# A sequence mixer and a mixture of experts on eight cores: items between statistics, norms and transposes, scatters and expert pieces spread out, halo rows first

## What was changed

Halo rows are loaded, normed and transposed ahead of the first tiles. The schedule of the first rows has three tables instead of two, so that statistics, norms and transposes of a pair of tiles come after different items. The 32 table scatters are issued two at a time with weight tiles 8 to 23 of the up projection instead of together ahead of tile 8, and the read of the table moves from pair 30 to pair 52. The conversions of expert weights are laid out anew (4 + 17 + 21 instead of 4 + 15 + 3 + 18 + 2). The first block's six pieces are issued one per two row tiles in the second half of the down projection instead of together at its start.

```diff
@@ -32,8 +32,8 @@
 NAB = 3
 NP = NI // 2
 NCONV = (NE - 1) * NPC
-CONV_A = 15
-CONV_U = 18
+CONV_A = 17
+CONV_U = 21
 KB = 1024
 SCRATCH = 4096
 RUN = 8192
@@ -316,16 +316,16 @@
 
 
         def st_a(tile):
-            return tile + 1 if tile < 4 else tile + 2
-
-        ST_H = 5
+            return tile + 2
+
+        ST_H = 1
         ST_B = NT + 1
 
 
         def pb0_a(t):
-            return t if t < 4 else t + 1
-
-        PB0_H = 4
+            return t + 1
+
+        PB0_H = 0
         PB0_B = NT + 1
         PB1_B = NT
         PB0_R = PB0_B + NT
@@ -338,8 +338,9 @@
             return PB0_R + (2 + 2 * j if j < NB - 1 else 2 * NB - 1)
 
 
-        STATS = {1: [4, 5], 2: [6], 3: [7], 4: [8, 9], 5: [10], 6: [11], 8: [12, 13], 9: [14], 10: [15]}
-        LEAD = {1: [4], 2: [5], 3: [6, 7], 4: [8], 5: [9], 6: [10, 11], 8: [12], 9: [13], 10: [14, 15]}
+        STATS = {0: [4, 5], 1: [6, 7], 4: [8, 9], 5: [10, 11], 8: [12, 13], 9: [14, 15]}
+        NORM = {1: [4, 5], 2: [6, 7], 5: [8, 9], 6: [10, 11], 9: [12, 13], 10: [14, 15]}
+        LEAD = {2: [4, 5], 3: [6, 7], 6: [8, 9], 7: [10, 11], 10: [12, 13], 11: [14, 15]}
         first = [items.index((0, c)) for c in range(NC)]
 
 
@@ -375,14 +376,13 @@
                 ins.then_inc(p_t1, 1)
 
             t.wait_ge(g_c, 2)
-            for tile in range(4):
-                transposes_a(tile)
             t.wait_ge(a_lh, 1)
-            t.wait_ge(v_t0, PB0_H)
             for k in range(KD):
                 ins = t.transpose(pb[0][0:128, k * 4:k * 4 + 3],
                                   hln[0:3, k * 128:(k + 1) * 128], ident[0:3, 0:3])
             ins.then_inc(p_t0, 1)
+            for tile in range(4):
+                transposes_a(tile)
 
 
             for i, (f, c) in enumerate(items):
@@ -693,31 +693,26 @@
                 taps(i)
 
             v.wait_ge(g_c, 3)
+            v.wait_ge(s_hx, 16)
+            row_stats(halo, 3, 0)
+            row_aggr(3, 0, 8)
             stats_a(0)
+            out0(PB0_H, rows3(xlh, KD, 3),
+                 pb[0][:, 0:KD * 4].rearrange("p (k c) -> p k c", k=KD)[:, :, 0:3])
             stats_a(1)
             stats_a(2)
             out0_rows(pb0_a(0), xT, 0)
             stats_a(3)
-            out0_rows(pb0_a(1), xT, 1)
-            v.wait_ge(s_hx, 16)
-            row_stats(halo, 3, 4)
-            row_aggr(3, 4, 8)
-            out0_rows(pb0_a(2), xT, 2)
-            out0_rows(pb0_a(3), xT, 3)
-            out0(PB0_H, rows3(xlh, KD, 3),
-                 pb[0][:, 0:KD * 4].rearrange("p (k c) -> p k c", k=KD)[:, :, 0:3])
+            for tile in range(1, 4):
+                out0_rows(pb0_a(tile), xT, tile)
             v.wait_ge(s_cs, 16 * 3)
             v.wait_ge(a_lh, 1)
             for i in range(12):
                 item_a(i)
-                if i == 3:
-                    for tile in LEAD[i]:
-                        out0_rows(pb0_a(tile), xT, tile)
-                for tile in STATS.get(i + 1, []):
+                for tile in STATS.get(i, []):
                     stats_a(tile)
-                if i != 3:
-                    for tile in LEAD.get(i, []):
-                        out0_rows(pb0_a(tile), xT, tile)
+                for tile in LEAD.get(i, []):
+                    out0_rows(pb0_a(tile), xT, tile)
             for i in range(12, NI):
                 item_a(i)
             h_out(NI - 1)
@@ -935,27 +930,20 @@
             a.dma_start(cw[:], cw_h).then_inc(s_cs, 16)
             a.dma_start(cb[:], cb_h).then_inc(s_cs, 16)
             a.dma_start(dd[:], dd_h).then_inc(s_cs, 16)
-            norm_a(0)
-            norm_a(1)
-            out1_rows(0, xT, 0)
-            norm_a(2)
-            out1_rows(1, xT, 1)
-            norm_a(3)
-            out1_rows(2, xT, 2)
             a.wait_ge(g_st, ST_H)
             norm_rows(hln[0:3, :], halo[0:3, :], 3, 8).then_inc(a_lh, 1)
+            norm_a(0)
+            for tile in range(1, 4):
+                norm_a(tile)
+                out1_rows(tile - 1, xT, tile - 1)
             out1_rows(3, xT, 3)
             a.wait_ge(s_cs, 16 * 3)
             for i in range(12):
                 item_a(i)
-                if i == 3:
-                    for tile in LEAD[i]:
-                        out1_rows(tile, xT, tile)
-                for tile in STATS.get(i + 1, []):
+                for tile in NORM.get(i, []):
                     norm_a(tile)
-                if i != 3:
-                    for tile in LEAD.get(i, []):
-                        out1_rows(tile, xT, tile)
+                for tile in LEAD.get(i, []):
+                    out1_rows(tile, xT, tile)
             for i in range(12, NI):
                 item_a(i)
             conv_silu(NI - 1)
@@ -1070,14 +1058,15 @@
             g.memset(zt[:], 0.0).then_inc(g_c, 1)
             g.dma_start(wg[:], wg_h).then_inc(s_wg, 16)
 
+            row_scales(3, ST_H, 8)
+            row_scales(128, st_a(0), 0)
             g.wait_ge(s_xa[1], 16)
             in_weights(0)
-            for tile in range(3):
-                row_scales(128, st_a(tile), tile)
+            row_scales(128, st_a(1), 1)
+            row_scales(128, st_a(2), 2)
             g.wait_ge(s_xa[3], 16)
             in_weights(1)
             row_scales(128, st_a(3), 3)
-            row_scales(3, ST_H, 8)
             in_weights(2)
             in_weights(3)
             conv = 0
@@ -1108,9 +1097,6 @@
                 row_scales(128, ST_B + tt + 1, tt % 8)
                 if tt % 4 == 1 and tt < 12:
                     up_weights(tt // 4)
-                if tt % 4 == 3 and tt < 12:
-                    convert(conv)
-                    conv += 1
 
             g.wait_ge(s_x1[0], x1_last[0])
             g.wait_ge(s_x1[1], x1_last[1])
@@ -1136,15 +1122,15 @@
             up_weights(3)
             conv0 = conv
             for f in range(4, NF):
-                if f == 8:
+                if 8 <= f < 24:
 
                     g.wait_ge(v_tb, 1)
                     g.wait_ge(s_ti, 16)
-                    for tt in range(NT):
-                        for k in range(2):
-                            g.indirect_dma_start(
-                                tb_h, bass.IndirectOffsetOnAxis(sli[:, k * NT + tt:k * NT + tt + 1], 0),
-                                val[:, (tt * 2 + k) * 2:(tt * 2 + k) * 2 + 2], None).then_inc(s_tb, 16)
+                    tt = f - 8
+                    for k in range(2):
+                        g.indirect_dma_start(
+                            tb_h, bass.IndirectOffsetOnAxis(sli[:, k * NT + tt:k * NT + tt + 1], 0),
+                            val[:, (tt * 2 + k) * 2:(tt * 2 + k) * 2 + 2], None).then_inc(s_tb, 16)
                 g.wait_ge(p_uu, 8 * (f // 2 - 1))
                 up_weights(f)
                 if f >= 24:
@@ -1155,14 +1141,6 @@
                     convert(conv)
                     conv += 1
             g.wait_ge(p_uu, NI)
-            for k in range(8):
-                g.wait_ge(p_d, 4 * k + 2)
-                g.dma_start(wd1[:, k * 4096:(k + 1) * 4096], sd_h[1, k],
-                            max_dma_last_dim=RUN).then_inc(s_we, 16)
-                if k % 2 == 1 and conv < NCONV:
-                    convert(conv)
-                    conv += 1
-
 
             last_row = g.to_reg((NE - 1) * 128 - 1)
 
@@ -1196,19 +1174,21 @@
                     out_h, bass.IndirectOffsetOnAxis(meta[:, 2 * L:2 * L + 1], 0), ysb[:], None,
                     compute_op=ALU.add).then_inc(s_y, 16)
 
-            g.wait_ge(s_cv, 16 * NCONV)
             g.wait_ge(v_wx, 1)
             g.wait_ge(s_mt, 16)
+            for k in range(8):
+                g.wait_ge(p_d, 4 * k + 2)
+                g.dma_start(wd1[:, k * 4096:(k + 1) * 4096], sd_h[1, k],
+                            max_dma_last_dim=RUN).then_inc(s_we, 16)
             g.wait_ge(s_z, 16)
-            for i in range(2):
-                g.wait_ge(s_x2[i], 16 * (NT // 2))
-            g.wait_ge(v_u, NI)
             for i in range(NAB):
                 g.wait_ge(s_a[i], pairs_of(i, NP - 1, NAB))
+            g.wait_ge(v_u, NI)
             rows(0)
-            g.wait_ge(p_d, 2 * NT)
             for i in range(NPC):
-                piece(0, i)
+                g.wait_ge(p_d, 2 * NT + 4 * i)
+                piece(0, (4 + i) % NPC)
+            g.wait_ge(s_cv, 16 * NCONV)
             g.wait_ge(p_t1, PB1_R + 1)
             rows(1)
             g.wait_ge(p_d, 4 * NT)
@@ -1292,13 +1272,12 @@
                 s.dma_start(xrd[u % 4][:], x1_h[q, tt * 128:(tt + 1) * 128, :]
                             ).then_inc(s_xd[u % 4], 16)
 
+            s.dma_start(halo[0:3, :], x_h[0:3, :]).then_inc(s_hx, 16)
             for tile in range(NT):
                 if tile >= NXA:
                     s.wait_ge(a_ln, tile - NXA + 1)
                 s.dma_start(xra[tile % NXA][:], x_h[3 + tile * 128:3 + (tile + 1) * 128, :]
                             ).then_inc(s_xa[tile % NXA], 16)
-                if tile == 3:
```

(3 more changed lines are left out.)

## The computation

```python
# x: (2, 8192, 2048) float32; the conv is causal, of width 4, along the 8192 rows
def mixer(x, w_in, w_out, conv_w, conv_b, D):        # 2048 -> 2 x 4096 -> 2048
    xi, gate = split(layernorm(x) @ w_in.T, 2)
    xc = depthwise_causal_conv(xi, conv_w) + conv_b
    return (silu(xc) * D * silu(gate)) @ w_out.T

def ffn(x):                                          # 8 experts of width 1024, top 2, and a shared one of 4096
    w, ids = top_k(softmax(x @ w_gate), 2); w = w / sum(w)
    routed = sum over the two experts e: w_e * (silu(x @ g_e) * (x @ u_e)) @ w_down[e]
    shared = (silu(x @ g_s) * (x @ u_s)) @ w_sh_down
    return routed + shared

x = x + mixer(x)
x = x + ffn(layernorm(x))
```

## Baseline

| what | value |
| --- | --- |
| time, median of 3 runs (lowest to highest) | 3858.57 us (3851.87 to 4298.66) |
| profiled execution, its own time | 3854.22 us |
| its span, slowest core (core 1 of 8) | 3852.3 us |
| spans of the eight cores | 3781.1 to 3852.3 us |
| TensorE busy on core 1 | 3642.0 us (95%) |
| VectorE, ScalarE, GpSimd busy | 976.9, 554.7, 528.1 us |

### One profiled run, no edit

The page is one execution under the profiler, slowest core; times in us unless marked ns, Lnnn a source line. Parts: engine busy times, 40 slices in busy tenths (PEclk is TensorE's granted clock), DMA queues, the critical chain, the costliest instruction groups (busy, mean ns, idle before and its releaser), DMA issues.

```text
span 3852.3 us, 47265 instructions; the slowest of 8 cores (3781.1 to 3852.3 us)
## 1 busy us (share of the span) xinstructions
PE 3642.0 (95%) x18266; PEld 1691.0 (44%) x18266; DVE 976.9 (25%) x1798; ACT 554.7 (14%) x774; POOL 528.1 (14%) x730
## 2 busy tenths in 40 slices
PE   5699999999999999979999999999499999999998
PEld 2344444444444444434444444444244444444443
DVE  5544555555511232111010010100001111111111
ACT  3322222222200112000000000000000111111111
POOL 2100000000000111030000000000001333433432
PEclk8878999999999999989999999999799999999999
DMA  8775576598577897537776799499944877768473
GB/s 228 88 110 83 86 106 94 90 137 126 120 186 197 220 228 176 74 56 111 111 113 108 113 147 148 130 195 207 202 156 162 243 201 203 207 174 227 83 196 60
DMA packets 169968, 568.60 MB, mean 148 GB/s; under 512 B 47123, under 2 KB 80019, under 8 KB 151699
## 3 DMA queue, kind: packets, MB, share of 16 engines
q0 software_dynamic: 94384, 363.52, 54.8%
q1 hardware_dynamic: 68022, 176.81, 15.2%
q10 hardware_dynamic: 7344, 25.27, 1.7%
HBM read 1027.31 MB, written 205.07 MB: 320 GB/s over the span
## 4 chain that ended last, share of the span: by engine, by line
PE 87%; DMA 5%; issue 2%; DVE 2%; another core or an unknown queue 1%; ACT 1%; POOL 1%; DVEq 0%; ACTq 0%; POOLq 0%; SPq 0%
PE p L559 14%; PE p L465 11%; PE p L399 11%; PE p L472 11%; PE p L415 11%; PE p L534 11%; PE p L441 9%; PE p L580 7%; DMA xrb<-x 2%; DMA x<-xrb 1%; DVE bst L614 1%; DMA ach<-ad 1%; DMA gua<-xwb,widx 0%; PE pb L510 0%
## 5 line engine op out<-in xcount | busy, mean ns | idle before, releaser
L534 PE MATMUL p<-wd,ach 128*128 128x512 bf16 x2048 | 448.3, 382 | 59.7 <-DMA ach<-ad 58.6
L399 PE MATMUL p<-xT,ring 128*128 128x512 bf16 x2048 | 490.5, 395 | 1.8 <-ACT xT L902 1.6
L465 PE MATMUL p<-x2T,ring 128*128 128x512 bf16 x2048 | 472.0, 383 | 18.0 <-issue 17.8
L415 PE MATMUL p<-xT,ring 128*128 128x512 bf16 x2048 | 475.7, 386 | 0.0
L472 PE MATMUL p<-x2T,ring 128*128 128x512 bf16 x2048 | 465.9, 380 | 6.8 <-issue 5.2
L441 PE MATMUL p<-wo,hch 128*128 128x512 bf16 x2048 | 446.4, 380 | 0.9 <-ACT sga L926 0.9
L534 PEld LDWEIGHTS p<-wd,ach 128*128 128x128 bf16 x2048 | 201.3, 98 | 306.3 <-issue 69.3
L399 PEld LDWEIGHTS p<-xT,ring 128*128 128x128 bf16 x2048 | 206.8, 101 | 262.3 <-issue 64.3
L465 PEld LDWEIGHTS p<-x2T,ring 128*128 128x128 bf16 x2048 | 201.1, 98 | 267.0 <-issue 30.7
L472 PEld LDWEIGHTS p<-x2T,ring 128*128 128x128 bf16 x2048 | 200.8, 98 | 250.8 <-issue 11.3
L415 PEld LDWEIGHTS p<-xT,ring 128*128 128x128 bf16 x2048 | 200.8, 99 | 243.6 <-issue 40.6
(11 more groups left out here) (142 smaller groups left out, 2220.8 us busy)
## 6 DMA issues: line engine op xcount, KB each, us to landing
xwb<-xw POOLq DMA_DIRECT2D x42, 2048.0 KB
ring<-wi POOLq DMA_DIRECT2D x32, 1024.0 KB, 10.2
hch<-hd SPq DMA_DIRECT2D x16, 2048.0 KB, 9.0
ring<-su POOLq DMA_DIRECT2D x32, 1024.0 KB, 15.3
ach<-ad SPq DMA_DIRECT2D x16, 2048.0 KB, 12.9
xrb<-x SPq DMA_DIRECT2D x48, 512.0 KB, 11.4
xra<-x SPq DMA_DIRECT2D x16, 1024.0 KB, 19.9
hd<-hb SPq DMA_DIRECT2D x64, 256.0 KB, 8.3
```

Source lines behind the costliest of these rows:

```text
L399: ins = t.matmul(p[po][:], w[:, k * 128:(k + 1) * 128], xs(xT, k)[:, c * 512:(c + 1) * 512], start=k == 0, stop=k == KD - 1)
L415: ins = t.matmul(p[po + 1][:], w[:, (KD + k) * 128:(KD + k + 1) * 128], xs(xT, k)[:, c * 512:(c + 1) * 512], start=k == 0, stop=k == KD - 1)
L465: ins = t.matmul(p[po][:], w[:, k * 128:(k + 1) * 128], xs(x2T, k)[:, c * 512:(c + 1) * 512], start=k == 0, stop=k == KD - 1)
L534: ins = t.matmul(p[idx % 4][:], ach[n % 2][:, f * 256 + (tt % 2) * 128:f * 256 + (tt % 2) * 128 + 128], w[:, f * 1024 + cc * 512:f * 1024 ...
```

## Expected

TensorE was taken to bound the kernel almost everywhere; 35 + 15 + 48 - 3 = 95 us on the slowest core, counted as 90 because other cores become slowest, gave 3768 us, range 3730 to 3818 us.

## Timing with the edit

New time over old: 0.9883, so faster.

| what | before | changed |
| --- | --- | --- |
| median of 4 runs each (lowest to highest) | 3855.22 us (3849.56 to 4298.66) | 3808.24 us (3806.11 to 3813.59) |
| changed / before | | 0.9883, 95% interval 0.9857 to 0.9909 |
| spans of the eight cores, profiled execution | 3781.1 to 3852.3 us | 3782.5 to 3806.2 us |
| TensorE busy, slowest core | 3642.0 us | 3605.3 us |

The change saves 47 us by these medians and 1.2% by the ratio, which is 45 us.

What follows compares the result with a forecast made beforehand.

Steps and rivals of the forecast that it cites:

- Down projection: Down projection: spreading the first expert block's six pieces removes 48 us of TensorE's 58.6 us wait for act chunks.
- strongest way to the other side: Down projection's second half: traffic exceeds the DMA queues, eight chunk loads each come some 12 us late; about 3875 us.
- Tables: Gate half of shared up projection: two scatters per weight tile remove about 15 us of 17.8 us "issue" waits.
- The conversions: Under the projections, where TensorE rarely waits for a DMA: five more weight conversions cost 0 to 5 us.
- The start: Input projection's first twelve items: an item between links of the norm chain, earlier halo included, saves 35 of 61 us.

Runs made afterwards that it cites:

- the second (0.9921): The unaltered changed kernel run again beside the kernel before, on another chip or at another time: 3811.86 us median, ratio 0.9921 (0.9902 to 0.9941).

## Afterwards

### Why the direction was right and the size was half

The forecast was 3768 us, 90 us less than before; measured were 3808 us, 47 less. The main cause of the shortfall is one line that the forecast did not price: the read of the routing table moved from pair 30 to pair 52 of the up projection. There it took 116.8 us to land instead of 22.5, SyncE could issue nothing for 110 us, and with the stores of act stopped TensorE waited 64.8 us (63.9 to 73.3 us on the eight cores). With that one read issued by ScalarE instead, at the same time, the kernel took 3743 us. The main cause of the saving that was left is the spreading of the first expert block's six pieces: with them together again the kernel took 3851 us instead of 3812.

That the kernel without this one wait, at 3743 us, comes near the forecast is in part luck. The new order of the start gave 9 us of the 35 forecast and the spread scatters nothing in the median of the cores, while 16.5 us in the output projection and 22 us of a lower clock in the profile of the kernel before, which nobody had counted, filled the gap.

- **Down projection, 48 us expected.** Right. The stage went from 491.5 to 443.0 us in the median of the cores, and undoing this part alone cost 39 us of the whole (37 by the ratios). It was read from the profile in the right way: the second half was compared with the first, where TensorE hardly waited. The forecast's strongest way to the other side, a chunk load some 12 us late eight times over, did not come: from 2700 to 2760 us TensorE was busy all 60 us in the changed kernel, at 229 GB/s.
- **Tables, 15 us expected.** The waits called "issue" at the up projection (23.0 us on the slowest core, 17.8 of them at the gate half) are down to at most 5.3 us on any core. They belong to the burst of 32 scatters: in the kernel before with only its read moved, where the burst stays, they were up to 33.8 us, and with the scatters spread at most 6.4 us in every run. How the burst stops TensorE is open. The median core gained nothing, as four cores before had at most 0.2 us of them; with spread scatters and no late wait the up projection takes 907.0 us against 908.3 before. It evens out the cores rather than making them faster.
- **The conversions, 0 to 5 us of loss expected, and nothing for the read.** This was the step that failed: the moved read stood in the sum at nothing, and it cost 64.8 us. "Under the projections, where TensorE rarely waits for a DMA" looked at what TensorE waits for, not at what SyncE's queue holds up. With the read of the kernel before moved to the same place and nothing else changed, three of eight cores waited some 60 us and the others 7 to 18 (3892 us beside 3831 us), so a part of the size comes from what else the change does, and that part is open. The DMA share around the new place was 1.03, and a transfer of 39 KB in 4992 elements suffers more from that than one of 256 KB: with the read ten pairs earlier it took 71.4 us, and the stores of act around it 7.6 us in the median. The Trainium skill, page "DMA: Bandwidth & Descriptors", section "Queues, rings and completion order", says that each DMA engine goes round the queues that have work and takes one packet from each. The landing times by place (22.5, 71.4, 116.8 us for the same read) agree with small packets waiting their turn behind large ones; which packets stood between was not looked at.
- **The start, 35 us expected.** The waits were read for more than they could give. The row at 201.74 us in the profile before, told there as item 12, is item 11: the kernel before transposes its last two tiles after item 10, and one more item runs before item 12. Item 12 began at 210.96 us on the slowest core before and at 199.21 us on the slowest core changed (start, duration, what; before, then changed):

```profile
210.96 4.20 PE p L399 x16
```

```profile
199.21 6.44 PE p L399 x16
```

  That is 11.8 us, of which some 10 are the order: with the old order put back into the changed kernel item 12 began at 209.1 us. Past the first four tiles the norms are in time now, and the waits for ScalarE's copies at the transposes fell from 28.2 to 2.9 us. But those for VectorE's copies rose from 22.7 to 35.1 us, and 6.7 us for weight tiles, 0.2 before, came on top. Statistics of a pair of tiles, an item and the copy of transposed rows are all VectorE's, and the second tile of a pair waits for the copy of the first. In the changed kernel's timeline, TensorE at the transposes of a pair (start, duration, what, idle before and its releaser):

```profile
115.05 0.61 PE L361 MATMUL pb<-ident,xba 128*128 128x128 bf16 x8
128.79 1.01 PE L355 MATMUL pb<-ident,xba 128*128 128x128 bf16 x8 [13.13 <-DVE xT L628]
```

VectorE in the same time:

```profile
115.12 2.47 DVE L614 BATCH_NORM_STATS2 bst<-xra 128x6 f32<-128x512 f32 x4
...
118.75 2.47 DVE L614 BATCH_NORM_STATS2 bst<-xra 128x6 f32<-128x512 f32 x4
...
122.56 0.69 DVE L664 CAST xib<-p 128x512 bf16<-128x512 f32 x1
...
125.58 1.60 DVE L674 SCALAR_TENSOR_TENSOR acc<-xib,cw_s,acc 128x512 f32<-128x512 bf16 x2
...
127.96 0.68 DVE L628 COPY xT<-pb 128x1024 bf16<-128x1024 bf16 x1
```

  Many waits of 2 to 5 us have become two of 13 and several of 2. The input projection as a whole did gain 31 us, near the forecast, but for other reasons: with the old order put back into the changed kernel it took 988 us against 979, so the order is worth 9 us. The other 22 are a stretch of lower clock in the first profile of the kernel before, told below, which did not come back with the old order, nor in the kernel before with only its read moved (987 us).
- **Output projection, nothing expected.** It gained 16.5 us in the median. The three conversions that stood between the row scales of the second norm are the only part of the change in that stage. In the kernel before, the DMA share from 1400 to 1470 us was 1.00 and TensorE was busy 60.6 us of 70; in the changed kernel 0.54 and 70. That they are the cause is an inference; they were not tried alone, but the stage took 454.5 to 454.7 us in every kernel without them and 471.6 us in the kernel before with only its read moved.

The terms by the stages' medians are -31.0 - 16.5 + 64.9 - 48.5 + 1.6 = -29.5 us. The slowest core gained more, 46 us from span to span, because the core that was slowest before had lost most in the up and the down projection.

### What to carry to other kernels

When a transfer is moved in a program, ask what stands behind it on the same queue, and how full the DMA engines are at the new place; a small transfer of many short elements belongs on a queue that nothing urgent shares (here the same read cost 65 us on one queue and nothing on the other). A large request that nothing needs soon is better spread over the work ahead of it, at the pace of a stretch that is known to run without waits. Waits that several links of one chain share can't be added up as a gain: see first which engine carries most of the links.

### What the runs showed of the hardware that was not expected

- **An issue on SyncE can stand for 110 us.** The read of 4992 elements of 8 bytes was itself issued in 0.8 us; an issue behind it on the same queue lasted 110.54 us. On ScalarE's queue the read took 132.4 us and the stores on SyncE's went on. The Trainium skill, page "DMA: Bandwidth & Descriptors", section "Issuing engines are not separate DMA queues", says that issuing from several engines saves only the time of issuing, usually small. Here that time was the whole loss: moving this one issue to ScalarE's queue took the kernel from 3808 to 3743 us (different comparisons; 0.9883 and 0.977 of the kernel before beside each). In the kernel before the same read held the queue too, for some 20 us, at no cost.
- **A granted clock of 0.81.** In the first profile of the kernel before, six of eight cores ran at this clock from item 11 on, about 204 us: two of them for 145 to 147 us, four for 127 to 129 us. Core 1; the columns are the stretch, its length, busy time of PE, PEld, DVE, ACT and POOL (with counts), granted clock, DMA share and GB/s:

```profile
200.00:250.00 50.00, 50.00 (x212) 21.73 (x211) 20.69 (x38) 10.67 (x16) 4.21 (x6) 0.79 0.58 90
250.00:300.00 50.00, 50.00 (x206) 20.96 (x205) 22.77 (x42) 11.59 (x18) 0.00 (x0) 0.81 0.80 110
...
350.00:400.00 50.00, 50.00 (x261) 23.12 (x260) 27.23 (x49) 13.52 (x21) 2.07 (x3) 1.00 0.62 93
```

  Sixteen matmuls took 4.20 us there and 3.45 us elsewhere, between the two levels of 1.2 and 2.4 GHz. TensorE was busy all the time, so no wait explains it. Just ahead of it, around the last waits for transposed rows, the granted clock was 0.50 on all eight cores (198 to 202 us); on two it came back to 1.00 and on six to 0.81. The two cores without it had an input projection of 986 to 988 us instead of 1009 to 1013. No core of any later profile showed it, with the old start or the new. The Trainium skill, page "TensorE: Matmul & The Clock Gate", section "Seeing it yourself", tells of a peak-current limit at 13/16 that takes a whole die once three of its cores run dense matmuls and holds while the load lasts. The level agrees; the rest does not show in this profile: the limit left out two cores of one die, ended under the same load after 127 to 147 us, and came back in no other long dense stretch of any profile. What sets it off is open. It probably makes the first comparison (0.9883) kinder to the change than the second (0.9921).
